# Reordered work around the expert stage and the windowed attention's rotation in a four-layer network

**Profile.** How to read it: one execution, slowest core, us unless ns; L and a number is a source line. 1 busy time by engine, 2 the same in 40 slices (tenths; PEclk the granted TensorE clock), 3 DMA queues, 4 the chain that set the end, 5 groups by cost and what they waited for, 6 DMA issues and landing times. The chain is left out here.

```text
span 3897.5 us, 100282 instructions
## 1 busy us (share of the span) xinstructions
PE 3238.9 (83%) x35677; PEld 2045.0 (52%) x35677; DVE 2833.2 (73%) x7053; ACT 1966.8 (50%) x4030; POOL 1704.7 (44%) x1604
## 2 busy tenths in 40 slices
PE   6588888888778399898968888888696888888878
PEld 5445555554555155555535556555463555555544
DVE  6777777775443588888858888888466888888767
ACT  4446666665434166666644555555233555555422
POOL 1233333332645433333326566656124665665434
PEclk9889999999689599999989999999898999999989
DMA  2210000000122100000001110010111101000011
GB/s 81 83 56 6 5 5 5 5 4 1 49 69 80 38 8 7 5 7 7 3 17 24 24 25 22 22 27 20 32 30 28 23 22 27 22 22 22 19 38 49
DMA packets 171478, 101.23 MB, mean 26 GB/s; under 512 B 81306, under 2 KB 154572, under 8 KB 171340
## 3 DMA queue, kind: packets, MB, share of 16 engines
q1 hardware_dynamic: 167244, 91.02, 9.1%
q0 software_dynamic: 4096, 8.40, 0.8%
HBM read 34.23 MB, written 20.45 MB: 14 GB/s over the span
## 5 line engine op out<-in xcount | busy, mean ns | idle before, releaser
L2281 POOL TENSOR_TENSOR win_swapped<-win_raw,win_w_sin 128x512 f32<-128x512 f32 x256 | 380.0, 1505 | 466.2 <-ACT win_raw L2201 466.2
L917 DVE TENSOR_REDUCE mha_neg_top<-mha_ps_s 128x2 f32<-128x512 f32 x512 | 340.9, 687 | 82.9 <-PE mha_ps_s L520 81.8
L2002 PE MATMUL win_bank<-win_w_w_qkv,win_h_t 128*128 128x512 f32 x768 | 395.5, 638 | 3.4 <-ACT win_h_t L2194 2.0
L733 ACT ACTIVATE gqa_probs<-gqa_ps_st 128x384 f32<-128x384 f32 x512 | 249.2, 494 | 221.2 <-PE gqa_ps_st L535 218.5
L2293 POOL TENSOR_TENSOR win_turned<-win_turned,win_swapped 128x1024 f32<-128x1024 f32 x128 | 349.4, 2729 | 23.8 <-issue 16.7
L733 ACT ACTIVATE mha_probs<-mha_ps_st 128x512 f32<-128x512 f32 x512 | 290.9, 602 | 128.0 <-PE mha_ps_st L526 127.7
L2326 DVE TENSOR_TENSOR win_scaled<-win_turned,win_inv_norm 128x1024 f32<-128x1024 f32 x128 | 287.1, 2243 | 24.9 <-issue 24.5
L914 DVE TENSOR_REDUCE gqa_neg_top<-gqa_ps_s 128x1 f32<-128x128 f32 x512 | 146.4, 286 | 137.3 <-PE gqa_ps_s L531 136.0
L2201 ACT COPY win_raw<-win_bank 128x512 f32<-128x512 f32 x256 | 149.4, 585 | 190.2 <-PE win_bank L2002 177.2
L2272 DVE TENSOR_TENSOR win_turned<-win_raw,win_w_cos 128x1024 f32<-128x1024 f32 x64 | 198.3, 3098 | 36.5 <-ACT win_raw L2201 26.6
L915 DVE TENSOR_REDUCE gqa_neg_top<-gqa_ps_s 128x1 f32<-128x256 f32 x512 | 211.9, 414 | 0.0
(11 more groups left out here) (352 smaller groups left out, 9572.4 us busy)
## 6 DMA issues: line engine op xcount, KB each, us to landing
win_v_ext<-win_v_ext SPq DMA_DIRECT2D x64, 260.0 KB, 3.4
win_v_ext<-win_v_ext SPq DMA_DIRECT2D x64, 130.0 KB, 3.3
moe_rows_in<-in_const_zeros SPq DMA_DIRECT2D x20, 256.0 KB
moe_xs<-moe_rows_in SPq DMA_DIRECT2D x20, 256.0 KB
moe_rows_out<-moe_y SPq DMA_DIRECT2D x20, 256.0 KB
sha_x_in<-in_x SPq DMA_DIRECT2D x32, 128.0 KB, 2.1
net_x_res<-in_x SPq DMA_DIRECT2D x32, 128.0 KB, 2.2
gqa_x_in<-net_x_res SPq DMA_DIRECT2D x32, 128.0 KB, 2.0
```

The source lines that it names most:

```text
L733: act.activation(probs[:, (u ^ 1) % 8, 0:n_cols], ps_st[u % 2][:, 0:n_cols], ACT.Exp, scale=scale)\
L917: last = dve.tensor_reduce(neg_top[:, :, h:h + 1], ps_s[h % 2][:, :].rearrange("p (t c) -> p t c", t=TILES), AX_X, ALU.max, negate=True)
L2002: pe.matmul(bank[t][:, :], h_t[:, t * P:(t + 1) * P], w_qkv[:, c, :], start=True, stop=True).then_inc(sem[done], 1)
L2281: pool.tensor_tensor(b[:, :, :, a:a + LD // 2], x[:, :, :, other:other + LD // 2], sin[c][:, :, a:a + LD // 2].unsqueeze(2).broadcast_to(h ...
```

**Old kernel.**

- three runs: 3893.54, 3898.13, 3900.64 us, median 3898.13
- profiled execution: 3899.32 us, span 3897.5 us
- PE, DVE busy: 3238.9 us (83%), 2833.2 us (73%)
- ACT, POOL busy: 1966.8 us (50%), 1704.7 us (44%)
- L2281 POOL sine products, 128x512: x256, mean 1505 ns
- L2293 POOL sum of both products, 128x1024: x128, mean 2729 ns
- L2272 POOL q cosine product, 128x1024: x64, mean 2387 ns
- L2272 DVE k cosine product, 128x1024: x64, mean 3098 ns
- L2326 DVE scaling by the norm, 128x1024: x128, mean 2243 ns
- L1368 POOL residual sums, 128x512, four in a row: 4.94 us

**Task.**

```python
# experts: top-1 of 8, hidden 256, on the RMS-normalised rows
h2 = rmsnorm(x, ln2_w)
top1 = jnp.argmax(h2 @ Wr + br, axis=-1)
u = jnp.einsum('td,edf->tef', h2, W1) + b1
act = u[..., :HID] * sigmoid(u[..., HID:])
y_all = jnp.einsum('teh,ehd->ted', act, W2) + b2
x = x + take(y_all, top1)

# windowed attention: 8 heads of 64, windows of 64 tokens (own and previous)
q, k, v = split(shift_token(x) @ wqkv)
q = l2norm(q) * q_scale;  k = l2norm(k) * k_scale
q = q * cos * scale + rotate_half(q) * sin * scale
k = k * cos / scale + rotate_half(k) * sin / scale
x = x + local_attention(q, k, v) @ wo
```

**Patch.** In the expert stage: the splitting of the biases moves from ahead of the first part to behind its slot assignment, and the transposed bias goes to another PSUM bank; ScalarE's squares are taken group by group between the copies for the router; GpSimd does twelve of the sixteen residual sums ahead of the first scatter and the last four behind the second; and the gathered rows are added at slots 13, 16, 19 and 22 of a part instead of 7, 12, 17 and 22. In the windowed attention: the cosine product of q moves from GpSimd to VectorE beside that of k, GpSimd's rotation of q starts only after the cosine product of k, and the norms of a sequence are taken behind the maxima of the one before, at the start of the next step.

```diff
-            pe.transpose(ps_r[0:EXPERTS * 2 * CHUNKS, 0:P], w["b1"][:, :, :].rearrange("p e c -> p (e c)"), ident[:, :])\
+            pe.transpose(ps_a[0:EXPERTS * 2 * CHUNKS, 0:P], w["b1"][:, :, :].rearrange("p e c -> p (e c)"), ident[:, :])\
...
-            squares(0)
+            for k in range(PER):
+                squares(k)
             for k in range(2 * PER):
                 take_h(k)
-                if k % 2 == 1 and k // 2 + 1 < PARTS:
-                    squares(k // 2 + 1)
+                squares(PER + k)
+            for k in range(3 * PER, PARTS * PER):
+                squares(k)
...
             x_norm(0)
             x_norm(1)
-            for q in range(2):
-                for k in range(q * PER, (q + 1) * PER):
-                    start_sum(k)
-                scatter(q)
-                x_norm(q + 2)
+            for k in range(n_groups - PER):
+                start_sum(k)
+            scatter(0)
+            x_norm(2)
+            scatter(1)
+            x_norm(3)
+            for k in range(n_groups - PER, n_groups):
+                start_sum(k)
             for q in range(PARTS):
                 for g in range(PER):
-                    if q + 2 < PARTS:
-                        start_sum((q + 2) * PER + g)
                     if q >= 1:
                         gather((q - 1) * PER + g)
...
+            def split_biases():
+                ...
             dve.memset(ones[:, :], 1.0)
             dve.tensor_copy(before[:, :], w["before"][:, :])
-            dve.memset(b1_rows[:, :, :].bitcast(U32), 0)
-            ...
-            dve.drain().then_inc(sem["bias_split"], 1)
             dve.drain().then_inc(sem["ready"], 1)
...
                 assign(q)
+                if q == 0:
+                    split_biases()
...
                 if q >= 1:
-                    if i in (7, 12, 17, 22):
-                        add_back((q - 1) * PER + i // 5 - 1)
-                    if i in (9, 14, 19):
-                        normalise((q - 1) * PER + i // 5 - 1)
-                if q >= 2 and i == 1:
+                    if i in (13, 16, 19, 22):
+                        add_back((q - 1) * PER + (i - 13) // 3)
+                    if i in (16, 19, 22):
+                        normalise((q - 1) * PER + (i - 16) // 3)
+                if q >= 2 and i == 3:
                     normalise((q - 1) * PER - 1)
...
             def rotate(s, c):
                 pool.wait_ge(sem["qk"[c] + "_raw"], s.n * 2 + 2)
+                if c == 0:
+                    pool.wait_ge(sem["k_cos_ready"], s.n + 1)
                 times_sin(c)
-                if c == 0:
-                    wait_count(pool, sem["q_ready"], s.n)
-                    times_cos(pool, 0)
                 pool.drain()
-                if c == 1:
-                    pool.wait_ge(sem["k_cos_ready"], s.n + 1)
                 pool.tensor_tensor(turned[c][:, :, :], turned[c][:, :, :], swapped[c][:, :, :], ALU.add)\
                     .then_inc(sem["qk"[c] + "_rotated"], 1)
...
-            def turn_k(s):
-                dve.drain()
-                dve.wait_ge(sem["k_raw"], s.n * 2 + 2)
-                times_cos(dve, 1).then_inc(sem["k_cos_ready"], 1)
+            def turn(s, c):
+                dve.drain()
+                dve.wait_ge(sem["qk"[c] + "_raw"], s.n * 2 + 2)
+                times_cos(dve, c).then_inc(sem["qk"[c] + "_cos_ready"], 1)
...
                 if do_scores:
+                    norms(s)
                     scale(s, 0)
                     scale(s, 1)
                 if front:
-                    turn_k(s + 1)
+                    turn(s + 1, 0)
+                    turn(s + 1, 1)
                 if finish:
                     residual(s - 2)
...
                 if do_scores:
                     maximum(s, 0)
-                if front:
-                    norms(s + 1)
```

More of the change, by code:

```diff
@@ L1324, in take_y, with squares @@
                 act.copy(y[m % 2][:, 0:many, :], ps_y[m % 2][:, 0:many, :]).then_inc(sem["y_copied"], 1)
-            def squares(q):
+            def squares(k):
+                q = k // PER
                 if q > 0:
-                    act.wait_ge(sem["ms_ready"], q * PER)
-                for k in range(q * PER, (q + 1) * PER):
[L1330 to L1334, removed]
-            squares(0)
+                    act.wait_ge(sem["ms_ready"], k - PER + 1)
+                for t in range(GROUP):
+                    i = k % PER * GROUP + t
+                    last = act.activation(sq[:, i, :], group_tile(x1_res, k, t), ACT.Square,
+                                          scale=root_mean, accum_out=ms[:, q, i:i + 1])
+                last.then_inc(sem["ms_ready"], 1)
+            for k in range(PER):
+                squares(k)
             for k in range(2 * PER):
                 take_h(k)
-                if k % 2 == 1 and k // 2 + 1 < PARTS:
-                    squares(k // 2 + 1)
+                squares(PER + k)
+            for k in range(3 * PER, PARTS * PER):
+                squares(k)
             last_n = PARTS * TILES_C - 1
@@ L1529, in normalise @@
                 last.then_inc(sem["added"], 1)
+            def split_biases():
+                dve.memset(b1_rows[:, :, :].bitcast(U32), 0)
+                dve.memset(b2_rows[:, :, :].bitcast(U32), 0)
+                dve.wait_ge(sem["b1_turned"], 1)
+                dve.tensor_copy(b1_t[:, :], ps_a[0:EXPERTS * 2 * CHUNKS, 0:P])
+                dve.drain()
+                for bias, piece, rest in ((b1_t, b1_piece, b1_rest), (w["b2"], b2_piece, b2_rest)):
+                    dve.tensor_copy(piece[0][:, :], bias[:, :])
+                    dve.drain()
+                    dve.tensor_tensor(rest[:, :], bias[:, :], piece[0][:, :], ALU.subtract)
+                    dve.drain()
+                    dve.tensor_copy(piece[1][:, :], rest[:, :])
+                    dve.drain()
+                    dve.tensor_tensor(piece[2][:, :], rest[:, :], piece[1][:, :], ALU.subtract)
+                dve.drain().then_inc(sem["bias_split"], 1)
             dve.memset(ones[:, :], 1.0)
             dve.tensor_copy(before[:, :], w["before"][:, :])
-            dve.memset(b1_rows[:, :, :].bitcast(U32), 0)
-            dve.memset(b2_rows[:, :, :].bitcast(U32), 0)
             for r in range(2):
@@ L1537, in _ @@
                 dve.memset(tiles_of[r][:, 0:EXPERTS], 0.0)
-            dve.wait_ge(sem["b1_turned"], 1)
-            dve.tensor_copy(b1_t[:, :], ps_r[0:EXPERTS * 2 * CHUNKS, 0:P])
-            dve.drain()
[L1541 to L1548, removed]
-            dve.drain().then_inc(sem["bias_split"], 1)
             dve.drain().then_inc(sem["ready"], 1)
@@ L1947, in windowed_attention @@
         names = ("zeroed ht_done ht_copied q_done k_done v_done q_raw k_raw v_taken q_squared k_squared "
-                 "k_cos_ready q_rotated k_rotated q_ready k_ready qt_done qt_copied kt_done kt_copied "
+                 "q_cos_ready k_cos_ready q_rotated k_rotated q_ready k_ready qt_done qt_copied kt_done kt_copied "
                  "s_done max_done m_rows_ready mt_done mt_copied st_done exp_done o_done norm_done "
```

**After the run.** Change in run time: -4.6%.

The kernel after takes 3718.92 us (median of 4 runs, 3717.02 to 3720.26) against 3896.93 us before (also of 4): a ratio of 0.954, 95% interval 0.9525 to 0.9554. The page of the kernel after has these rows for the windowed layers.

The account below looks back on a forecast made before the run. The prediction took TensorE to set the pace in the windowed layers, held up by VectorE, with VectorE's gathered-row waits delaying the experts: 3898 - 149 - 22 = 3727 us, likeliest 3735 as some waits reappear, range 3695 to 3805.

Parts of the forecast that it names:

- TensorE sets the pace; two waits on VectorE in each step go: Windowed layers: waits of 1.55 and 0.79 us go; step 22.86 to about 20.6 us, 149 us over both layers.
- A 1024-wide product of 1.23 us takes 3.36 beside GpSimd, and holding GpSimd back removes this: Windowed step: without the collision, two scalings and two cosines take about 5 us, and the 0.79 us residual wait goes.
- The 1.55 us wait for the maxima goes because the norms move: Windowed step: norm arithmetic delays the running maximum; moving it behind the maximum removes TensorE's 1.55 us wait.
- GpSimd's four operations fit in the rest of the step: Windowed step: GpSimd, starting after both cosine products, fits four operations of about 2.4 us each in the remaining time.
- The named way to a slower kernel: Windowed step: VectorE limits, GpSimd's tail hits next splits and scalings; 1 us more per step, about 3940 us; slower 0.05.
- Adding the gathered rows later saves 22 us: Expert stage: adding rows about six slots of 1.85 us later hides some two thirds of VectorE's 34.2 us waits.
- Bias work off the front and sums ahead of the scatter cancel to 0: Expert stage: about 5 us of bias work leaves; twelve residual sums of 1.24 us use it up; counted 0.
- The allowance of 8 us for new waits: Whole kernel: some waits usually reappear elsewhere, so the likeliest time was put at 3735 us instead of 3727.
- the sum without the allowance: Whole kernel: 3898 less 149 (windowed layers) and 22 (experts) gives 3727 us.

**Why the prediction was right, and which of its steps were not.**

The prediction was 3735 us, in a range of 3695 to 3805; 3718.92 us were measured. The main cause of the gain is that GpSimd no longer works on SBUF tensors at the same time as VectorE in the part of a windowed step on which TensorE depends. With both cosine products on VectorE and GpSimd held back behind them, and nothing else changed, the kernel went from 3898.6 to 3747.76 us, 151 of the 178 us. With all of the change in place but GpSimd free to start its sine product early it took 4025.62 us; with GpSimd held back but the q cosine left on it, 3721.99 us. So the holding back brings the gain there, not the moving of the cosine from one engine to the other. The two windowed layers give 163.4 us of the gain by the stage lengths in the traces, the experts 15.4.

- "TensorE sets the pace; two waits on VectorE in each step go": right, both waits are gone in the middle of the layers. The mean step there fell from 22.85 to 20.34 us, 2.5 us, where the forecast had 2.25; over two layers 163.4 us against the forecast 149. The forecast step of 20.6 us was some 0.3 us too long.
- "A 1024-wide product of 1.23 us takes 3.36 beside GpSimd, and holding GpSimd back removes this": right. The means fell from 3098 to 1225 ns (cosine) and from 2243 to 1226 ns (scaling).
- "The 1.55 us wait for the maxima goes because the norms move": this step failed. With only both cosine products on VectorE and GpSimd held back, the norms stayed where they were, the maximum started as late as before (1.83 us behind the projection instead of 1.84), and the wait was gone; the layers fell to 694.6 and 694.8 us, and the mean step to 20.33 and 20.36 us, as with all of the change. What had held TensorE up besides the late start were two tiny operations that split the maxima: over the 64 steps they took 931 and 1079 ns on average beside GpSimd's sine product, and 192 and 176 ns in the kernel after. Moving the norms brings only the last 6 to 7 us per layer (688.3 and 688.1), and these lie at the ends of a layer, not in its repeated step: TensorE's waits for the split maxima fell from 22.5 to 7.7 us in all. Without the holding back it costs: the norms moved alone made the kernel 4067.26 us. The two parts don't add up; the second is only good behind the first.
- "GpSimd's four operations fit in the rest of the step": right, and even five do: with the q cosine left on GpSimd they ended 1.14 us into the next step and cost nothing that can be measured. The named way to a slower kernel, VectorE becoming the limit, did not happen: TensorE waits neither for the split maxima nor for the residual in the traced step, and VectorE is busy 69% of the span instead of 73%.
- "Adding the gathered rows later saves 22 us": the mechanism was right, the term was too large. VectorE's waits for the rows fell from 34.2 to 13.6 us. But the sum took them as TensorE's loss one for one, and they are not: with the rows added early again VectorE's waits were 33.0 us, 19.4 more than in the kernel after, while TensorE's waits for the gated product were 28.7 instead of 14.5 us and the slots 14.9 us longer. That kernel took 3738.47 us. The reading of the move was loose too: only the first of the four groups of a part moves by six slots, the others by 4, 2 and 0.
- "Bias work off the front and sums ahead of the scatter cancel to 0": nearly, but not in the way forecast. The first slot came 4.1 us later, since twelve sums on GpSimd stretched VectorE's slot assignment (seven of its additions took 8.17 instead of 2.04 us). With the sums in their old places the first slot came 6.8 us sooner and the slots then took 4.4 us longer, for 3716.80 us in all: the same time within the intervals.
- The allowance of 8 us for new waits was not needed. The errors of the windows (+14.4 us) and of the experts (-6.6 us) had opposite signs, so the sum without the allowance, 3727 us, is 8 us off; that the two partly cancel is luck.

The page "SBUF — State Buffer" of the Trainium skill, section "SBUF: two separate sides", states that VectorE and GpSimd share one pair of ports as an exclusive lock, held for a whole instruction, that the loser blocks fully, and that VectorE operations with two SBUF inputs or in a 2-port mode take part in it. The traces agree. In the kernel before, a scaling of 1.23 us that began at 2292.01 us took 3.36 us beside a GpSimd product that ran until 2294.29: the wait for that product and then the operation itself would be 3.51 us. The maximum, which reads PSUM, took 681 to 694 ns in each of its 256 operations, though in the traced step GpSimd's sine product began in the middle of it (680 to 695 ns after the change). The first split has one input and was slowed too; in which mode it ran no trace shows.

Of the slots' shortening the later adding leaves 4.2 us unexplained (238.3 to 234.1 us). The sums that no longer stand among the gathers account for it by size: with them back the slots took 4.4 us longer. What stays open: why the kernel with the rows added early is another 4.3 us longer outside the experts' stage. And a kernel with GpSimd held back alone, the q cosine left on it and the norms unmoved, was not run, so the share of the holding back is measured with the norms moved and not on the kernel before.

**What to carry to other kernels.**

When VectorE and GpSimd both work on SBUF tensors, try giving them separate stretches of a loop body. With the norms moved, one semaphore that keeps GpSimd idle until VectorE's part of the critical chain is done was worth 307 us here (4025.62 against 3718.92 us), and the choice of engine for the q cosine nothing that can be measured (3721.99 us). Before putting a wait down to an operation's place in the order, compare the durations of the small operations in front of it with the same operations elsewhere in the trace. And try parts of a reordering apart: the same move of the norms cost 168.7 us alone (4067.26 against 3898.6) and brings 6 to 7 us per layer once GpSimd is held back. Look also at where in a loop a gain lies: those 6 to 7 us stand in its first and last steps.

**What the runs showed of the hardware that was not expected.**

A wait of TensorE can cost more than its length. With the norms moved alone TensorE waited 3.8 us for the residual in a step, and with all of the change but the holding back 3.3 us (means of 24 steps). In the traced steps the waits were 3.81 and 3.22 us, and the granted clock of the six microseconds behind them was 0.72 and 0.73 on average, and eight transposes that take 1.06 to 1.09 us at full clock took 1.97 and 1.94. In the kernel before, with waits of 1.55 and 0.79 us in the traced step, it was 0.99 over the steps from 2100 to 2700 us. In the traced step with the norms moved alone a net 1.47 us more of waiting came with a step 2.86 us longer. The stretch behind the wait in the kernel without the holding back:

```profile
2305.50:2311.90 6.40, 3.26 (x83) 2.73 (x81) 6.14 (x5) 2.89 (x4) 3.84 (x2) 0.99 0.00 0
2311.90:2318.00 6.10, 6.03 (x54) 4.54 (x58) 3.60 (x6) 2.25 (x4) 4.30 (x3) 0.73 0.00 0
```

The page "TensorE: Matmul & The Clock Gate" of the Trainium skill, section "Part 1: The HAM clock gate", states that the array's clock stands at 1.2 GHz after idling and at 2.4 GHz once it has been busy; the traces agree: the stretches behind the waits were granted 0.72 and 0.73 on average, between these two levels, and their transposes took nearly twice as long.

The smallest operations suffer the most by the collision, relative to their size: three additions of 128x8 elements on VectorE took 3.15 us beside GpSimd's residual sums, and 0.65 us without them, while a 128x1024 product went from 1.23 to 3.36 us.
